# Two turns of eight instead of three behind the last threshold of a 128-of-256 selection

**Profile.** How to read it: one execution, slowest core, us unless ns; L and a number is a source line. 1 busy time by engine, 2 the same in 40 slices (tenths; PEclk the granted TensorE clock), 3 DMA queues, 4 the chain that set the end, 5 groups by cost and what they waited for, 6 DMA issues and landing times. The chain is left out here.

```text
span 671.8 us, 14058 instructions
## 1 busy us (share of the span) xinstructions
PE 494.4 (74%) x3870; PEld 405.6 (60%) x3871; DVE 405.3 (60%) x1592; ACT 360.4 (54%) x1002; POOL 272.2 (41%) x449
## 2 busy tenths in 40 slices
PE   5767885564576586787878885746499999999940
PEld 1646675233554444566665774632299999999930
DVE  5745554375898887985588877875233343343416
ACT  3154342688578977556767655320156656556510
POOL 2032260264533334342312665777234544444540
PEclk9578896776888656899998888756699999999985
DMA  8500000000000000005000000116557777777219
GB/s 248 147 1 2 2 2 2 1 0 1 1 0 1 1 0 2 0 1 230 26 2 1 33 29 30 44 52 198 178 161 194 202 190 191 189 202 193 78 52 324
DMA packets 44145, 53.98 MB, mean 80 GB/s; under 512 B 9950, under 2 KB 28643, under 8 KB 43836
## 3 DMA queue, kind: packets, MB, share of 16 engines
q1 hardware_dynamic: 37468, 42.69, 22.3%
q0 software_dynamic: 4608, 8.54, 3.7%
q10 hardware_dynamic: 2016, 2.13, 1.0%
HBM read 41.56 MB, written 12.81 MB: 81 GB/s over the span
## 5 line engine op out<-in xcount | busy, mean ns | idle before, releaser
L1516 POOL DMA_INDIRECT ys_rows<-yo,dest x80 | 78.6, 983 | 95.6 <-POOLq L1513 80.7
L1812 ACT ACTIVATE early_weights<-acc,work 128x128 f32<-128x128 f32 x320 | 87.1, 383 | 55.0 <-ACTq L1809 54.9
L2139 PE MATMUL acc<-w_all,early_weights 128*128 x640 | 85.0, 281 | 1.7 <-issue 0.4
L2128 PE MATMUL acc<-xT,work 128*128 128x128 f32 x640 | 79.9, 279 | 1.8 <-PEq L2124 1.8
L2139 PEld LDWEIGHTS acc<-w_all,early_weights 128*128 128x128 f32 x640 | 77.5, 191 | 5.8 <-issue 3.5
L1554 ACT ACTIVATE signs<-act,neg_t 128x512 bf16<-128x512 f32 (+1 forms) x108 | 68.9, 640 | 17.4 <-POOL neg_t L1416 11.5
L2128 PEld LDWEIGHTS acc<-xT,work 128*128 128x128 f32 x640 | 76.0, 195 | 3.0 <-issue 2.9
L716 POOL DMA_INDIRECT xs_rows<-xr,posi x64 | 63.4, 991 | 18.6 <-issue 18.3
L1344 DVE COPY xT<-acc 128x256 f32<-128x256 f32 x40 | 17.0, 425 | 73.8 <-DVEq L1343 73.8
L148 POOL TENSOR_TENSOR rstd<-mv,cst 128x3 f32<-128x3 f32 x8 | 6.9, 867 | 91.1 <-POOLq L147 88.7
L1857 PE MATMUL acc<-ident,kept 128*128 128x128 f32 x120 | 22.1, 350 | 25.4 <-DVEq L1063 15.7
(11 more groups left out here) (321 smaller groups left out, 1227.8 us busy)
## 6 DMA issues: line engine op xcount, KB each, us to landing
work<-in_w1b SPq DMA_DIRECT2D x74, 258.0 KB, 2.8
xg<-xs_rows SPq DMA_DIRECT2D x80, 66.0 KB, 2.0
w_all<-in_w SPq DMA_DIRECT2D x1, 4096.0 KB, 13.6
w_all<-ys_rows SPq DMA_DIRECT2D x16, 256.0 KB, 5.8
code_r<-in_ids SPq DMA_DIRECT2D x1, 2048.0 KB, 8.4
out<-h SPq DMA_DIRECT2D x16, 128.0 KB, 3.5
work<-in_w1b ACTq DMA_DIRECT2D x6, 258.0 KB
ys_rows<-yo,dest POOLq DMA_INDIRECT x80
```

The source lines that it names most:

```text
L1516: nc.gpsimd.indirect_dma_start(ys_dram[:, :], bass.IndirectOffsetOnAxis(dest[:, m, n:n + 1], 0), yo[:, m, n, :], None, bounds_check=TOPK * ...
L1812: m = nc.scalar.activation(hid[:, at, c, :], acc[:, at, c * P:(c + 1) * P], ACT.Gelu, bias=w1b[:, n, FF + c:FF + c + 1])
L2128: t = nc.tensor.matmul(acc[:, at, c * P:(c + 1) * P], w1b[:, n, c * P:(c + 1) * P], xT[:, at, :], start=True, stop=True)
L2139: t = nc.tensor.matmul(acc[:, at, 0:P], hid[:, at, c, :], w2_all[:, bass.ds(row // REGION, 1), c, :].rearrange("p a c -> p (a c)"), start= ...
```

**Timings so far.**

- time, median of 3 runs: 675.9 us (672.22 to 675.99)
- time of the profiled execution: 674.57 us
- its span: 671.8 us, 14058 instructions
- TensorE (PE) busy: 494.4 us (74%)
- VectorE (DVE) busy: 405.3 us (60%)
- ScalarE (ACT) busy: 360.4 us (54%)
- GpSimd (POOL) busy: 272.2 us (41%)

**Computes.**

```python
def _L0_ffn_ref(x, input_patterns, process_input_weights, process_values, output_input_weights, output_patterns):
    K_INPUT, K_PROCESS, K_OUTPUT = (64, 128, 64)
    input_acts = _gelu(jnp.einsum('bsd,nd->bsn', x, input_patterns))           # 512 wide
    top_in_acts, top_in_idx = jax.lax.top_k(input_acts, K_INPUT)
    input_repr = jnp.zeros((B, S, n_in), dtype=x.dtype).at[bi, si, top_in_idx].set(top_in_acts)
    process_acts = _gelu(jnp.einsum('bsn,pn->bsp', input_repr, process_input_weights))   # 256 wide
    top_p_acts, top_p_idx = jax.lax.top_k(process_acts, K_PROCESS)             # 128 of 256: the change
    sel_values = process_values[top_p_idx]
    p_weights = jax.nn.softmax(top_p_acts, axis=-1)
    agg_value = jnp.einsum('bsk,bskd->bsd', p_weights, sel_values)
    output_acts = _gelu(jnp.einsum('bsd,od->bso', agg_value, output_input_weights))      # 512 wide
    top_o_acts, top_o_idx = jax.lax.top_k(output_acts, K_OUTPUT)
    sel_patterns = output_patterns[top_o_idx]
    return jnp.einsum('bsk,bskm->bsm', top_o_acts, sel_patterns)
```

**Modification.** The process phase gets a window of 16 ranks instead of 24. So `top_weights` makes two turns of eight instead of three, the thresholds aim at 120 activations above them instead of 116 (`k - window // 2`), `spare` is 16 wide, and `far` is measured from 8 with a reach of 8 instead of from 12 with a reach of 12. `WIDEST`, the width of `rank_no`, `spare`, `top` and `found`, falls to 16 too.

```diff
-WINDOW, WINDOW_PROC = 16, 24
+WINDOW, WINDOW_PROC = 16, 16
 WIDEST = max(WINDOW, WINDOW_PROC)
```

**Effect.** The edit cost 0.86% of the run time.

The changed kernel took 679.13 us (median of 9 runs, 676.62 to 682.59) against 673.21 us for the kernel before (9 runs, 669.03 to 675.99): ratio 1.0086, 95% interval 1.0057 to 1.0115. It is slower, though VectorE has less to do. Its profiled execution took 677.44 us, with a span of 675.4 us. A trace shows one execution only; those of the changed kernel ranged over 6 us.

The account below looks back on a forecast made before the run. VectorE and ScalarE were taken to share the limit of the middle phase. Of the 9.6 us of work VectorE loses, 2.4 us were to reach the end: 675.9 - 2.4 = 673.5 us, range 667 to 735.

Parts of the forecast that it names:

- a fall into the loop of exact selection: Middle phase: a unit failing the narrower test pays some 42 us; slower by over 1% had chance 0.40.
- what a turn costs and that it goes: Middle phase, four units: one turn of 2.39 us leaves each, so VectorE loses 9.6 us of work.
- the waits that take the turns' place: VectorE: first unit's turn becomes waiting for ScalarE's activation; after the last unit it already waits 1.66 us for the flag.
- the term of 2.4 us: Whole kernel: 2.4 us off 675.9 us, as little of VectorE's 9.6 us reaches the end.
- 1.75 us to give up: ScalarE, 213 to 240 us: busy 12.48 of 13 and 12.77 of 14 us; hardly more moves the later units.
- The way to the other side: Middle phase: one row under 112 positive activations of 256 sends its unit to the loop; 715 us, over 800 for four.

**Why the prediction of a small gain was wrong.**

The prediction said 673.5 us, a gain of 2.4, range 667 to 735, and gave an end slower by over 1% a chance of 0.40, all for one reason: a fall into the loop of exact selection. The kernel became 0.86 per cent slower (1.0057 to 1.0115), within 1%, and for another reason. The 2.4 us were taken off 675.9 us, the median of the first three runs of the kernel before; over nine runs it took 673.21.

The traces are cut where VectorE reads the flag of a unit (L1038): the process stage runs from the flag of unit 3 to that of unit 7, the output stage from there to that of unit 11, and the attention stage on to the last row maximum (L1140). The added matmuls spoken of below compute nothing that is read.

**The main cause.** The missing turn costs the time and, as far as the traces show, by what it does to TensorE: the turn was off the path, so its going gained nothing, and without it the low stretches of TensorE's clock fall where they cost more. Three runs show that the turn is it: with the turn alone taken out (ranks 17 to 24 left out, all else as before) the ratio was 1.0069, with the turn put back under the changed thresholds 1.0016, and with the turn gone but every tile in its old place 1.0092. That the clock is the way by which it costs is read from the traces; no run took the gap away. In the traces process and output stages took 51.48 + 51.41 = 102.89 us before and 55.18 + 51.38 = 106.56 us after, with 54.5 and 61.0 us of them at half clock. In the traces of the turn alone taken out and of the old places kept, the two stages took 103.0 us with about 54.5 at half clock, as before, and the loss is nearly all in the attention stage: 137.8 us against 134.64. A run shows that the low clock costs time in the first two stages: matmuls added where TensorE waits took them to 101.21 us in the changed kernel, from 106.56 or 103.0, and the whole from 1.0086 to 1.0002. The same matmuls in the kernel with the turn took it to 0.9947, so they helped both and did not close the gap. Over the runs the mean granted clock was 0.835 for the changed kernel (9 runs) and 0.843 for the kernel before (24 runs).

**Right: what a turn costs and that it goes.** One turn was put at 2.39 us and four at 9.6; VectorE's busy time in the process stage fell from 44.22 to 34.76 us, by 9.46.

**Right: the waits that take the turns' place.** The first unit's turn was expected to become a wait for ScalarE's activation: that wait went from 0.98 to 3.75 us. Behind the last process unit the prediction had VectorE waiting for the flag already, so that a turn less would only be more waiting: that wait went from 1.66 to 6.20 us in the changed kernel. With the turn alone taken out it was 0.70 us, and the wait stood one unit earlier, 6.06 us.

**The step that failed: the term of 2.4 us.** ScalarE was taken to have 1.75 us to give up in 27, and the end to come forward by about that; for the 0.65 us from there to 2.4 the prediction gives no row. The end did not come forward at all, and ScalarE gave nothing up: in the process stage it was busy 45.48 of 51.48 us before and 45.55 of 55.18 after. Of five traces without the turn and without added matmuls, two had process and output stages of 103.0 us together, against 102.9 with it; the 1.5 us gained in the process stage were given back in the output stage, which had been taken to follow along. In the other three (the changed kernel, and the same with two or four useless maxima added on VectorE ahead of the attention stage) the process stage took 55.2 us. The sum left TensorE's matmuls at the durations of the trace before, as if they belonged to the program. They go by the clock: the 512-column matmuls of unit 4 (six instructions) took 2.84 us before, at a granted clock of 1.00, and 5.49 us after, at 0.50, and the flag for which VectorE waits stands behind them in TensorE's order. The trace of the kernel before could have warned: the same six took 2.84 us in the first process unit, 3.01 in the second and 5.48 in the third.

The Trainium skill, TensorE: Matmul & The Clock Gate, says under "What's actually happening" that a clock gate sets TensorE's rate by how busy it has lately been, and that this watch runs free and does not start anew with a kernel. The trace agrees in part. The clock fell with TensorE's wait of 3.46 us for VectorE ahead of the slow matmuls of unit 4 (0.96 from 200 to 204 us, 0.50 from 204 to 208), and the same instructions took 55.2 or 49.9 us in different traces. But it did not rise with the work that followed, 9.93 us without a break:

```profile
204.34:214.27 9.93, 9.93 (x30) 5.59 (x30) 7.77 (x36) 6.42 (x23) 2.25 (x11) 0.50 0.00 0
```

Under "HAM oscillation — how this bites in real kernels" the same page of the Trainium skill tells of a kernel whose waits bring the low clock back each time. The run with matmuls added in the waits goes the way that this suggests: its two stages had a granted clock of 0.79 and 0.87 instead of 0.68 and 0.75, and took 1.8 to 5.35 us less than in the traces without the added work.

**A stage that the prediction left out.** The attention stage, unchanged, took 134.64 us before and 137.31 us after; it is 2.67 of the 6.34 us by which the three stages grew together. In the changed kernel with its rank buffers kept 24 wide it took 137.83 us. Of the 3.19 us more, 3.06 lie in the steps from the fourth maximum to the fifth and on to the sixth; up to the fourth both kernels took 63.74 us at full clock. The two steps in the kernel before (length, busy time of TensorE, its weight loads, VectorE, ScalarE and GpSimd, then the granted clock):

```profile
358.35:378.56 20.21, 16.47 (x100) 12.53 (x100) 15.78 (x68) 13.19 (x33) 6.75 (x8) 0.92 0.03 11
378.56:397.38 18.82, 15.50 (x91) 13.32 (x91) 14.06 (x61) 10.51 (x28) 12.42 (x14) 0.82 0.10 33
```

and in the changed kernel with 24-wide buffers:

```profile
356.05:377.90 21.85, 18.12 (x100) 13.28 (x100) 15.70 (x68) 13.30 (x33) 6.76 (x8) 0.84 0.03 10
377.90:398.14 20.24, 15.24 (x91) 13.23 (x91) 14.02 (x61) 10.52 (x28) 13.66 (x15) 0.83 0.09 31
```

In the first of them the difference can be seen on one line, six instructions of 512 columns, before and with 24-wide buffers:

```profile
362.33 4.23 PE L1913 MATMUL acc<-w_qkvg,xTb 128*128 128x512 f32 x6 [0.58 <-ACT xTb L1619]
```

```profile
360.02 5.49 PE L1913 MATMUL acc<-w_qkvg,xTb 128*128 128x512 f32 x6 [0.58 <-ACT xTb L1619]
```

The wait ahead of them is the same 0.58 us. In the second step the share of low clock is nearly equal (0.82 and 0.83), and yet it took 1.42 us more. What differs is where it fell, before and with 24-wide buffers:

```profile
386.93 1.28 PE L1927 MATMUL acc<-kst,opening 128*128 128x2 f32 x10 [0.75 <-POOL kst L1456]
```

```profile
386.28 1.97 PE L1927 MATMUL acc<-kst,opening 128*128 128x2 f32 x10 [2.43 <-POOL kst L1456]
```

Before, the matmuls ahead of this wait for GpSimd were the slow ones and used up part of the wait; with 24-wide buffers they were fast, and the matmuls behind it were slow. The turn does not cost the stage its time by itself: with four useless maxima, 2.9 us, ahead of it the stage took 135.02 us without the turn, and a kernel with the turn (and with added matmuls) had 137.80 us. So the length goes by where the low stretches of the clock fall in the stage, and not by their sum: with the turn put back it was 134.69 us at 0.94, and with the four maxima 135.02 at 0.91.

**The way to the other side.** The prediction's slow end was a row with fewer than 112 positive activations, at 715 us for one unit. It did not happen: no instruction of the loop ran in the changed kernel, so no row of 1536 fell outside. The prediction had left that open. That the 679.13 us lie inside the range of 667 to 735 is luck: it reached above 675.9 for this loop alone, and nothing in it stood for the clock.

**What stays open.** With matmuls added in the process and output stages of both kernels the one with the turn still stayed ahead, by 0.55 per cent, and by 0.76 with more of them in the attention stage. Neither can be told from the 0.86 without them, so no run has shown that the gap between the kernels is the clock's, and a cost of the missing turn by another way is not ruled out. What speaks for the clock: the mean granted clock over the runs was 0.849 and 0.852 in the first of these pairs and 0.850 and 0.856 in the second, lower each time without the turn, and the traces of the second pair differ in half-clock time (34.2 and 30.7 us over process and output) and in attention (139.30 and 137.80 us). Why the kernel without the turn meets the less lucky pattern more often was not settled. A matmul added ahead of the router's did not raise the clock of the attention stage, so there the clock is seen in the traces and was not moved by a run. Each kernel has one trace, and its runs range over 4 to 13 us, so how often each pattern comes is not known.

**What to carry to other kernels.**

Work taken from one of the two busiest engines of a stage gains only as far as the other can move; look at what each wait behind the stage ends on, and count the following stages too. Where TensorE does small fp32 groups between waits, its durations are not a property of the program: read the granted clock beside them, and price a change with both levels. A change of under one per cent may come from where the low clock falls. A run that puts the removed work back tells whether the work is the cause; one that fills TensorE's waits tells what the low clock costs, but has to be made for both kernels before anything is said of the gap between them.

**What was not expected of the hardware.**

- Work that computes nothing made both kernels faster: nine fp32 matmuls of 384 columns, in waits of TensorE, took the kernel before to a ratio of 0.9947 (0.9906 to 0.9989) and the changed one from 1.0086 (1.0057 to 1.0115) to 1.0002 (0.9975 to 1.0029). With more of them in the attention stage the ratios were 0.9969 and 1.0045.
- In these traces a stage took one of a few lengths and repeated them closely: the process stage 51.48 and 51.48 us in two kernels with the turn, 49.95 and 49.87, or 55.18, 55.22 and 55.20 us, in kernels without it.
- A stretch of TensorE that is mostly busy can stay at half clock: from 240 to 250 us of the kernel before it was busy 7.60 us of 10 with a granted clock of 0.50. In the changed kernel it was busy without a break from 204.34 to 214.27 us, at 0.50 throughout.
